# The first of four weight folds with its pieces in halves and k outermost, x loaded later in two halves, and eight idle matmuls ahead

## The diff under test

The first two pieces of fold 0 are loaded and converted in halves of one step of k each. Fold 0's matmuls run with k outermost over four PSUM banks. Eight matmuls on the constant tile mean_f, whose result is overwritten, come first. x of the first round is loaded as two transfers, requested after the hi parts of folds 2 and 3. The cast of mean_w moves to the front of VectorE's program.

```diff
-            for q in range(N_FOLD):
+            for half in range(2):
+                for n, q in enumerate(FOLD_ORDER[:2]):
+                    cols = slice(half * T, (half + 1) * T)
+                    sp.dma_start(fold_staging[:, n, cols], fold_w[q, :, cols]).then_inc((fold_in if half else first_in)[n], 16)
+            for q in range(2, N_FOLD):
                 if q >= 4:
                     sp.wait_ge(w_lo, q - 3)
...
-            pool.memset(mean_f[:, :], 1.0 / D)
+            pool.memset(mean_f[:, :], 1.0 / D).then_inc(mean_set, 1)
...
+                if f == 0:
+
+                    for k in range(KT):
+                        if k == 0:
+                            pe.wait_ge(first_lo, 2)
+                        elif k < 3:
+                            pe.wait_ge(w_lo, 2 * k)
+                        (lh, ll), (rh, rl) = operand(0, k), operand(1, k)
+                        for m in range(KT):
+                            cols = slice(m * P, (m + 1) * P)
+                            pe.matmul(bank[m][:, :], lh[:, cols], rh, start=k == 0, stop=False)
+                            pe.matmul(bank[m][:, :], lh[:, cols], rl, start=False, stop=False)
+                            done = pe.matmul(bank[m][:, :], ll[:, cols], rh, start=False, stop=k == KT - 1)
+                            if k == KT - 1:
+                                done.then_inc(fold_done, 1)
+                    return
...
+            pe.wait_ge(mean_set, 1)
+            for n in range(8):
+                pe.matmul(bank[7][:, 0:P], mean_f[:, :], mean_f[:, :], start=True, stop=True)
             for f in range(FOLDS):
                 fold(f)
...
             def fold_hi(f):
                 if f >= 2:
                     act.wait_ge(fold_done, KT * (f - 1))
+                if f == 0:
+                    for n, q in enumerate(FOLD_ORDER[:2]):
+                        act.wait_ge(first_in[n], 16)
+                        act.activation(fold_piece(0, q)[0][:, 0, :], fold_stage(n)[:, 0, :], ACT.Copy).then_inc(first_hi, 1)
                 for n, q in enumerate(FOLD_ORDER):
+                    k = slice(1, 2) if f == 0 and n < 2 else slice(0, 2)
                     act.wait_ge(fold_in[n], 16 * (f + 1))
-                    act.activation(fold_piece(f, q)[0], fold_stage(n), ACT.Copy).then_inc(w_hi, 1)
+                    act.activation(fold_piece(f, q)[0][:, k, :], fold_stage(n)[:, k, :], ACT.Copy).then_inc(w_hi, 1)
...
+            def first_x(b):
+                act.dma_start(xs[:, b, :, :], x_t[0, :, b, :, :]).then_inc(x_in[b], 16)
+
             fold_hi(0)
             fold_hi(1)
-            act.dma_start(xs[:, :, :, :], x_t[0]).then_inc(x_in, 16)
             fold_copy(0)
             fold_hi(2)
+            first_x(0)
             fold_copy(1)
             fold_hi(3)
-            act.wait_ge(x_in, 16)
+            first_x(1)
             x_split(0, 0)
             fold_copy(2)
...
             def fold_lo(f):
+                if f == 0:
+                    for n, q in enumerate(FOLD_ORDER[:2]):
+                        dve.wait_ge(first_hi, n + 1)
+                        hi, lo = fold_piece(0, q)
+                        dve.tensor_tensor(lo[:, 0, :], fold_stage(n)[:, 0, :], f32(hi)[:, 0, :], ALU.subtract).then_inc(first_lo, 1)
                 for n, q in enumerate(FOLD_ORDER):
+                    k = slice(1, 2) if f == 0 and n < 2 else slice(0, 2)
                     dve.wait_ge(w_hi, 4 * f + n + 1)
                     hi, lo = fold_piece(f, q)
-                    dve.tensor_tensor(lo, fold_stage(n), f32(hi), ALU.subtract).then_inc(w_lo, 1)
-
+                    dve.tensor_tensor(lo[:, k, :], fold_stage(n)[:, k, :], f32(hi)[:, k, :], ALU.subtract).then_inc(w_lo, 1)
+
+            dve.wait_ge(iota_ready, 2)
+            dve.tensor_copy(mean_w[:, :], mean_f[:, :]).then_inc(const_ready, 1)
             for f in range(FOLDS):
                 fold_lo(f)
             x_split(0, 0)
             for name in ("A0", "A1", "U0", "U1"):
                 split_lo((0, name))
 
-            dve.wait_ge(iota_ready, 2)
-            dve.tensor_copy(mean_w[:, :], mean_f[:, :]).then_inc(const_ready, 1)
```

More of the change, by code:

```diff
@@ L364, in build @@
         fold_in = [sem(f"fold_in{i}") for i in range(4)]
-        fold_done, fold_raw = sem("fold_done"), sem("fold_raw")
+        fold_done, fold_raw, mean_set = sem("fold_done"), sem("fold_raw"), sem("mean_set")
+        first_in, first_hi, first_lo = [sem(f"first_in{n}") for n in range(2)], sem("first_hi"), sem("first_lo")
         fold_out = [sem("fold_out0"), sem("fold_out1")]
-        x_in, x_early, x_res, x_kept = (sem(n) for n in ("x_in", "x_early", "x_res", "x_kept"))
+        x_in = [sem(f"x_in{b}") for b in range(GROUP)]
+        x_early, x_res, x_kept = (sem(n) for n in ("x_early", "x_res", "x_kept"))
         small_in, role_in, avec_in = sem("small_in"), sem("role_in"), sem("avec_in")
@@ L775, in residual @@
             def residual(r, b):
[L777 to L781, removed]
+                if r == 0:
+                    pool.wait_ge(x_in[b], 16)
+                elif b == 0:
+                    pool.wait_ge(x_res, 16 * r)
                 pool.wait_ge(added, added_at(r, CH - 1, b, KT - 1))
@@ L1254, in x_split @@
                     act.wait_ge(x_early, 16 * r)
+                else:
+                    act.wait_ge(x_in[b], 16)
                 for k in range(0, KT, 2):
```

## What the kernel has to compute

```python
q = x @ Wq
k = x @ Wk
v = x @ Wv
attn = jnp.einsum('btd,bTd->btT', q, k) * scale
attn = jax.nn.softmax(attn, axis=-1)
attn_out = jnp.einsum('btT,bTd->btd', attn, v) @ Wp + bp
```

## The kernel as it stood

| what | value |
| --- | --- |
| median of 3 runs | 2130.74 us |
| time of the profiled execution | 2130.36 us |
| its span | 2128.4 us |
| granted TensorE clock, mean | 0.998 |
| PE busy | 2076.7 us (98%) |
| DVE busy | 1617.5 us (76%) |
| ACT busy | 1095.2 us (51%) |
| mean DMA rate over the span | 98 GB/s |
| mean DMA rate, first 75 us | 272 GB/s |
| request to landing, a piece of a fold (median) | 5.3 us |
| request to landing, x (2048 KB, issued at 17.19 us) | 11.7 us |

### Profiler output for the unedited kernel

The page is one execution under the profiler, slowest core; times in us unless marked ns, Lnnn a source line. Parts: engine busy times, 40 slices in busy tenths (PEclk is TensorE's granted clock), DMA queues, the critical chain, the costliest instruction groups (busy, mean ns, idle before and its releaser), DMA issues.

```text
span 2128.4 us, 24934 instructions
## 1 busy us (share of the span) xinstructions
PE 2076.7 (98%) x9112; PEld 1695.8 (80%) x9112; DVE 1617.5 (76%) x1927; ACT 1095.2 (51%) x1623; POOL 742.0 (35%) x704
## 2 busy tenths in 40 slices
PE   8999999999999999999999999999999999999997
PEld 6888887888787887888887888788888888778884
DVE  4358878777867878877776887977686888887676
ACT  5256635454447654544553755544444666354444
POOL 1243336663002234766100232655400042455520
PEclk9999999999999999999999999999999999999999
DMA  8892243443212323443303222312130323321211
GB/s 299 236 233 85 96 116 93 118 108 88 104 67 82 122 74 88 125 120 89 119 26 131 87 70 83 74 60 60 48 121 6 144 73 108 85 60 50 60 60 40
DMA packets 170984, 207.77 MB, mean 98 GB/s; under 512 B 9152, under 2 KB 135616, under 8 KB 166864
## 3 DMA queue, kind: packets, MB, share of 16 engines
q1 hardware_dynamic: 164448, 174.35, 25.1%
q0 software_dynamic: 5184, 25.54, 6.6%
q10 hardware_dynamic: 1232, 6.29, 0.8%
HBM read 185.18 MB, written 53.48 MB: 112 GB/s over the span
## 4 chain that ended last, share of the span: by engine, by line
PE 81%; DVE 12%; ACT 3%; issue 3%; DMA 2%; SPq 0%; ACTq 0%; DVEq 0%
PE bank L832 27%; PE bank L834 27%; PE bank L833 27%; DVE ring L1678 2%; DVE vc L1720 2%; DMA fold_staging<-fold_w 1%; DVE pc L1845 1%; ACT ring L1233 1%; DVE lsum L2123 1%; DVE xa L1715 1%; DVE pc L1947 1%; ACT raw L1376 1%; PE bank L1201 0%; DVE xs L2128 0%; DVE xs L2081 0%
## 5 line engine op out<-in xcount | busy, mean ns | idle before, releaser
L1678 DVE TENSOR_TENSOR ring<-stage,ring 128x1024 fp32r<-128x1024 f32 (+1 forms) x288 | 362.5, 1270 | 93.1 <-ACT ring L1233 92.7
L832 PE MATMUL bank<-xa,ring 128*128 128x512 f32 x1016 | 396.7, 390 | 4.3 <-DVE xs L2081 2.1
L833 PE MATMUL bank<-xa,ring 128*128 128x512 f32 x1016 | 395.4, 389 | 0.0
L834 PE MATMUL bank<-xa,ring 128*128 128x512 f32 x1016 | 395.4, 389 | 0.0
L1233 ACT ACTIVATE ring<-stage 128x1024 fp32r<-128x1024 f32 (+1 forms) x288 | 271.4, 963 | 116.1 <-PE bank L834 66.0
L832 PE MATMUL bank<-ph_hi,ring 128*128 128x512 f32 x808 | 317.5, 393 | 6.2 <-issue 2.3
L834 PE MATMUL bank<-ph_hi,ring 128*128 128x512 f32 x808 | 314.6, 389 | 0.0
L833 PE MATMUL bank<-ph_lo,ring 128*128 128x512 f32 x808 | 314.5, 389 | 0.0
L832 PE MATMUL bank<-vc,ring 128*128 128x512 f32 x704 | 275.7, 392 | 9.8 <-DVE ring L1678 6.1
L833 PE MATMUL bank<-vc,ring 128*128 128x512 f32 x704 | 274.1, 389 | 0.0
L834 PE MATMUL bank<-vc,ring 128*128 128x512 f32 x704 | 274.1, 389 | 0.0
(11 more groups left out here) (185 smaller groups left out, 3668.7 us busy)
## 6 DMA issues: line engine op xcount, KB each, us to landing
stage<-mod_w SPq DMA_DIRECT2D x128, 256.0 KB, 3.4
stage<-ready_up SPq DMA_DIRECT2D x28, 896.0 KB, 5.1
stage_pair<-ready_pair SPq DMA_DIRECT2D x12, 1792.0 KB, 9.6
stage<-mod_w SPq DMA_DIRECT2D x32, 512.0 KB, 5.1
ready_up<-cms_w SPq DMA_DIRECT2D x98, 128.0 KB, 3.7
ready_pair<-cms_w SPq DMA_DIRECT2D x42, 256.0 KB, 5.0
ready_up<-ready_up POOLq DMA_DIRECT2D x70, 128.0 KB, 5.2
fold_staging<-fold_w SPq DMA_DIRECT2D x16, 512.0 KB, 5.3
```

Of the source, the lines that this page charges most:

```text
L832: pe.matmul(dst, lh, rh, start=start and n == 0, stop=False, skip_group_check=not start)
L833: pe.matmul(dst, lh, rl, start=False, stop=False, skip_group_check=not start)
L834: done = pe.matmul(dst, ll, rh, start=False, stop=n == last, skip_group_check=not start)
L1678: dve.tensor_tensor(ring_part(key, 1), staged(key), f32(ring_part(key, 0)), ALU.subtract).then_inc(w_lo, 1)
```

## A guess before measuring

TensorE bounds: paced by converted weight pieces for 56 us, then nearly always busy. Saving 4.1 us, less 0.6 given back, leaves 3.5; the cast's 1.3 makes 4.8, so 2126.0 us, range 2124.0 to 2128.6.

## Measured

New time over old: 0.9984, so close to no change.

| | before | after |
| --- | --- | --- |
| median of 18 runs | 2132.34 us | 2127.86 us |
| range of the 18 runs | 2128.88 to 2136.24 | 2126.19 to 2132.32 |
| profiled execution | 2130.36 us | 2126.42 us |
| its span | 2128.4 us | 2124.6 us |
| PE busy | 2076.7 us | 2079.4 us |

The ratio of the times is 0.9984, with a 95% interval of 0.9977 to 0.9990: 3.4 us less, between 2.1 and 4.9. (The two medians in the table lie 4.5 us apart, which is inside that interval.) In the profiled executions nearly the whole gain lies in the first 56 us: the first attention starts 3.52 us earlier, and what follows takes 0.3 us less.

A forecast was written before the change was run, and what follows sets the result against it.

The forecast's parts named there:

- The step that failed: First fold's last pieces stay bound by their transfers, ready at 12.0 us; second fold's last piece ready at 19.50.
- the 24 matmuls that need only the first two pieces: First fold: with k outermost and the full clock, these are done before 12.0 us, leaving 24 instead of 42.
- The halves with k outermost start the first fold earlier: First fold: first two subtractions end near 6.2 us rather than 8.3; with k outermost, 4.1 us saved.
- The place of x: Third fold: x requested behind its last piece, wanted near 30.5 us; at most a small wait, if late up to 3 back.
- The feared collision of x with the fourth fold's pieces and the stores: After 30 us: first attention waits some 9 us for x, giving 2135 us; chance of slower 0.04.
- The cast: After the fourth fold: moving the cast of mean_w to the front of VectorE's work adds 1.3 us.
- The clock: First fold: idle matmuls warm it to full, 0.23 us a matmul; if still low, about 1 us back.
- What is won here should reach the end unchanged: From 56 us on TensorE is nearly always busy, so gains in the first 56 us reach the end.

## Looking back

### Why the prediction named the right gains and put them too high

The main cause of the measured outcome: the first attention starts 3.52 us earlier (52.44 instead of 55.96), and the rest takes as long as before (2072.2 and 2072.4 us). About 1.4 of the 3.5 us come from casting mean_w early: with that alone moved, the attention started at 54.60. The other 2.1 us come from the first fold's early start, kept by the late request of x. The forecast was 4.8 us, 0.22% of the time, with a chance of 0.60 for more than 0.2%. Measured were 3.4 us, 0.16% (0.10 to 0.23%). That interval holds 0.2% too, and the forecast lies at its edge, so that the size was off is read from the traces: 3.5 us where the first attention starts, and not 4.8.

**The step that failed** said that the first fold's last pieces stay bound by their transfers, so their moment of 12.0 us stays, and that the second fold's last piece is ready at 19.50 as before. In the changed kernel these moments were 13.33 and 20.98. So the second fold started at 18.96 and not at 17.5, and it waited until 21.03. At the end of the fourth fold 2.0 us of the early start were left and not 3.5. The 1.5 us by which the second fold's last piece was late is the missing part of the sum; by the same arithmetic the attention would else have begun near 51.0. That the first fold's last piece was late cost nothing in the end: with the second fold's last piece at 20.98 and six matmuls of 0.227 us ahead of it, that fold could have begun as late as 19.6. For the same reason a smaller miss stayed hidden: the 24 matmuls that need only the first two pieces were forecast to be done before 12.0, and ended near 12.4, as the second halves of those pieces were ready only at 9.46.

**What made the pieces late.** Here the first and the second fold's last pieces are the fourth and the eighth. Requested whole, the first pieces arrived at 369 to 410 GB/s between 3 and 5 us (four traces); requested as halves by columns, at 206 to 247 GB/s (three traces). With whole requests the fourth piece was ready at 11.4 to 11.9 us and the eighth at 18.8 to 19.7. With halves by columns they were ready at 13.2 to 13.3 and 21.0 in two traces, and at 11.8 and 18.9 in the third. So the lower rate is shown, each time. That it costs the 1.5 us is likely but not certain, as one execution in three made it good. Why the rate is lower stays open. Halves by partitions, with rows of 4 KB, arrived no faster (201 to 279 GB/s between 3 and 6 us), but with the DMA engines busy and not, as with halves by columns, partly idle, so that run doesn't clear the rows of 2 KB. Another candidate is that SyncE takes about 0.46 us for a request: with halves it requests the third piece at 2.74 us, with whole transfers at 1.80. No run parts the two. The Trainium skill ("DMA: Bandwidth & Descriptors", section "Why small descriptors are slow (HBM only)") gives a fixed cost of about 3 cycles for each packet on trn2, beside 32 bytes for each cycle. An estimate from that page makes rows of 2 KB about 2% slower than rows of 4 KB; the traces show some 40% less, so that cost is too small to be the cause here.

**The halves with k outermost start the first fold earlier: right.** It began at 5.97 us (forecast 6.2) instead of 8.39. But the transfer in halves adds little to it. With whole transfers, and only the conversion in halves and k outermost, the attention started at 52.72, 0.28 us later than in the changed kernel, and that with a stretch at the low clock that cost 1.7 us. The conversion in halves and k outermost were not run one without the other, so how the 2.1 us divide between them is not shown.

**The place of x: right, and worth more than forecast.** I had the third fold's last piece ready in time once x is requested behind it; it came at 30.18. With x at its old place the changed kernel waited 2.26 us in the third fold, and then ran at the low clock for another 3.7 us. Its attention started at 55.81, so nearly all of the gain was gone. Yet in the kernel before, the place of x is worth 0.3 us at most: with the cast and x moved, the third fold's start and the attention are 21.76 us apart, with the cast alone 22.08. (Its attention came later all the same, 55.21 against 54.60, as its first fold had more slow matmuls.) So the late x is worth much only together with the early fold. The feared collision of x with the fourth fold's pieces and the stores did not come: PE had no wait between 21.03 us and the first attention.

**The cast: right.** Forecast 1.3 us, measured 1.36 when moved alone.

**The clock: near in size, wrong about what it is worth.** I had put 1 us on a low clock in the first fold, and counted on the idle matmuls to prevent it. With whole transfers the slow stretch cost 1.7 us. Without the idle matmuls the second fold started 0.8 us later, and the attention 0.03 us later, because the late piece of the second fold hid it. In the changed kernel PE idled 0.92 us after the idle matmuls, and the first fold's matmuls were 0.23 us apart from the second on. With whole transfers it idled 2.60 us, and the matmuls were slow after the first two. With x at its old place, the same program up to 16 us, it idled 1.09 us, and the first matmul was already slow; so it was after the 5.75 us with the pieces split by partitions. So the idle matmuls did what they were there for in one of four executions, and that it was the profiled one of the changed kernel is partly luck. The Trainium skill ("TensorE: Matmul & The Clock Gate", section "What's actually happening") says that the default state is throttled and that activity releases it; the trace without idle matmuls agrees, with 13 matmuls 0.43 us apart and then 0.23. The same section calls the number of slow matmuls variable from run to run. The traces agree: the two kernels with whole first pieces and the cast moved are the same program up to 17 us, and one had 6 slow matmuls in the first fold, the other 12.

**"What is won here should reach the end unchanged": borne out.** The gain is 3.5 us at 52 us and 3.8 us at the end of the span. But a single execution can hide it, as waits later in the kernel differ from one to the next by more than that.

### What to carry to other kernels

When an early stage is fed by transfers, a gain is worth only what the next gate lets through. Write down every gate (which piece, needed when, ready when), and allow each ready time the spread that several traces show; one trace is one draw. Splitting the conversion and putting k outermost starts the work earlier without touching the transfers; splitting the transfer itself lowered the rate here. And look at what else is in flight when the newly early stage needs its data: moving that transfer was worth 0.3 us at most before the change and 3.4 us after it.

### What the runs showed of the hardware that I had not expected

- A wait can cost more than its length. With x at its old place a wait of 2.26 us in the third fold was followed by 3.7 us in which nine matmuls started 0.33 to 0.43 us apart instead of 0.23, at a granted clock of 0.50 from 34 to 37 us: about 1.7 us on top.
- Between 3 and 5 us, 206 to 247 GB/s arrived where four requests of 256 KB came first, and 369 to 410 where all were of 512 KB, with the DMA engines' busy share down from between 0.96 and 1.05 to between 0.76 and 0.83.
- The granted clock in the windows doesn't tell of the first slow stretch: without idle matmuls it reads 1.00 from 0 to 12 us, while the matmuls are 0.43 us apart. The distance between starts does.
- A wait in the middle of each of the four rounds is either 1.7 us long or 0.2 us and less, and which it is differs from round to round and from execution to execution. The kernel before, 300 to 340 us:

```profile
PE bank L832 <- DVE vc L1720: 1.7, 1, 1.7
```

and the timeline of PE of the kernel after, at the same place in the first round:

```profile
321.33 0.50 PE L838 MATMUL bank<-vc,ring 128*128 128x512 f32 x1 [0.19 <-DVE vc L1756]
```

The profiled execution of before had two long ones and took 2072.4 us from the first attention on; that of after had one and took 2072.2. Over the eight traces, those with one or two long waits took 2072.2 to 2073.1 us, and those with three or four 2075.9 to 2076.2 (three with the cast alone moved, four with whole transfers and with the split by partitions). Such steps of some 4 us are large beside the spread of 6 to 7 us between runs of one kernel, and beside a gain of 3.4. What decides between the short and the long wait was not looked into.
